# Expert tiles of an audio tower on one core: rows loaded in 32x32 blocks and transposed by VectorE instead of TensorE

## The chip, the cores and the metric

The kernel runs on one core of a Trainium2 chip. The metric is the device time of the whole program in microseconds (us), lower is better. TensorE is called PE below, VectorE DVE, ScalarE ACT, GpSimd POOL and SyncE SP. All arrays of this stage are float32.

## The reference, cut to what matters

```python
# token recurrence, then pooling over pairs of frames
z = [tanh(|core[0]| * X*X)]
for i in range(4):
    X = tanh(X @ W_in[i] + b_in[i])
    z.append(tanh((|core[i+1]| * X*X) @ W_out[i] + b_out[i]))
h = mean(z); h = mean over each two frames          # 64 x 187 rows of 128
# attention with 8 heads
h = h + attention(layernorm(h), Q, V)
# experts, one of 8 for each row, and a shared network
x = layernorm(h)
wts, idx = top_k(x @ gate_w.T, 1); comb = one_hot(idx) * softmax(wts)   # = 1 for the chosen one
g = silu(x @ w1[e].T) * (x @ w3[e].T)               # inner size 512
h = h + sum_e (g * comb) @ w2[e].T + gelu(x @ sw1.T) @ sw2.T
```

## The kernel before

Phase 1 runs over 32 pairs of sequences, in a software pipeline: recurrence, attention, second layer norm and the choice of an expert for each row. GpSimd scatters every normed row, with its number behind it (IDW = 132 floats), into `sorted_rows` in device memory, so that the rows of one expert lie together and each expert's list is filled up to a multiple of 128. VectorE works out a table: for each tile of 128 rows, where it lies (`tab_row`) and which expert's weights it needs (`tab_w`).

Between the phases come 32 dense blocks of 384 rows (DENSE = 32) for the shared network: `shared_up` and `shared_down` on PE, a GELU on ACT, an addition on DVE. In block FIRST_ROWS = 26 SP issues the loads of the first four tiles (BANKED = 4 buffers, `got`).

Phase 2 runs over 101 tiles (TILES). Tiles 0 to 7 and 88 to 100 are written out, tiles 8 to 87 are a loop with eight tiles in a turn (`tiles`). For each tile:
- SP loads its 128 rows with their numbers in one transfer (`load_rows`, L400 and L401). For tile t+4 it waits until GpSimd has cast the numbers of tile t and PE has transposed tile t (`more_rows`, L461).
- PE transposes the rows into PSUM (`rows_T`, L1247), ACT copies them to `xgT` (`xgT_copy`, L692; `xgT` lies in the memory of `xn`). `xgT` has two buffers.
- ACT and DVE copy the expert's w1 and w3 to fixed places (`up_copy`, L685 on ACT and L975 on DVE). Each reads its place from `tab_w` into a register first (L683, L973).
- PE multiplies both with `xgT` (`up`, L1263: four products of 128x128 for w1, four for w3; the trace has two records for each float32 product, thus x8 and x8). `up(t)` waits for `xgT` of tile t, for both weight copies, and for `hidden(t-2)`.
- ACT takes the tanh (`activate`, L699), DVE makes the gated value in two passes (`hidden`, L983 and L988; the second waits for the first by a semaphore).
- PE multiplies with w2 (`down`, the second half of its `step2`, L1275), DVE copies the result (L997), GpSimd casts the row numbers (`cast_ids`, L581) and adds the rows to the output in device memory by an indirect transfer (L587).

Each engine's order in a step t is written out by hand:
- PE: up(t+1), rows_T(t+2), down(t)
- ACT: up_copy(t+2), tanh of t+1, xgT_copy(t+2)
- DVE: up_copy(t+2), hidden(t+1), copy of the result of t
- GpSimd: cast_ids(t+1), add_to_out(t)

Ahead of step 0, PE does rows_T(0), the shared product of block 30, rows_T(1), that of block 31, and up(0). ACT does xgT_copy(0), up_copy(0), xgT_copy(1), up_copy(1) and the tanh of tile 0. DVE does up_copy(0), up_copy(1), the addition of the last dense block and hidden(0).

In the trace a tile's memory has the name under which it was made: `got` shows as z, `xgT` as xn, `half_tanh`, `gate_u` and `hidT` as sq, the w1 and w3 of all experts as wide.

Of the kernel before, what the change touches and what calls it, by code (L numbers as in the profile page):

```python
# [38 lines left out]
ACT = mybir.ActivationFunctionType  # L39
AX = mybir.AxisListType  # L40

D = 128
# [3 lines left out]
PAIRS = BATCH // 2  # L46
HALF = TOK
COLS = 2 * HALF
RT = -(-COLS // 128)
# [9 lines left out]
E = 8  # L59
# [4 lines left out]
REGION = CAP_TILES + 1  # L64
CAP = REGION * 128
IDW = D + 4
# [5 lines left out]
BANKED = 4  # L72
LISTED = 8
# [8 lines left out]
FIRST_ROWS = DENSE - 6  # L82
RES = 4


def wait(eng, sem, count):

    if not (isinstance(count, int) and count <= 0):
        eng.wait_ge(sem, count)


def wait_apart(eng, sem, count, met):


    if not isinstance(count, int):
        count = eng.to_reg(count)
        eng.wait_ge(met, 1)
    wait(eng, sem, count)
# [28 lines left out]
def has(tile):  # L127
    return not isinstance(tile, int) or 0 <= tile < TILES
# [17 lines left out]
def tower(nc, xT, w_in, b_in, w_out, b_out, core, q_w, v_w, gate_w, w1, w3, w2, sw1, sw2, out):  # L146
    ctx = ExitStack()
    with ctx:
# [23 lines left out]
        ident = sb("ident", [128, 128])  # L172
# [79 lines left out]
        tab_row = sb("tab_row", [1, TILES], I32)  # L252
        tab_w = sb("tab_w", [1, TILES], I32)

        tile_ids = [sb(f"tile_ids{i}", [128, 1], I32) for i in range(RES)]


        z_flat = [z[i][:, :, :].rearrange("p a n -> p (a n)") for i in range(LAYERS + 1)]
        got = [z_flat[i][:, 0:IDW] for i in range(BANKED)]
        xgT = [xn[:, i, :] for i in range(2)]  # L260
        res = [h_raw[:, i, :] for i in range(RT)] + [h_res[0][:, 0, :]]
        half_tanh, gate_u, *hidT = (
# [9 lines left out]
        pT0_ps, pT1_ps, pv_ps, d_ps = bank  # L272
# [12 lines left out]
        def mix_bank(a, u):  # L285

            return pT0_ps if isinstance(a, int) and a < 2 and u % 2 else mix_ps

        def mix_free(a, u):

# [28 lines left out]
        def probs_T_bank(n):  # L319
# [3 lines left out]
        sorted_rows = nc.dram_tensor("sorted_rows", (E * CAP + 128, IDW), F32, kind="Internal").ap()  # L323
# [3 lines left out]
        s = {n: sem(n) for n in (  # L327
            "mixer_weights", "biases", "core_loaded", "attn_weights", "expert_weights", "shared_weights",
            "filled", "dummy_rows",
            "gp_const", "dve_const", "core_ready",  # L330
            "xin_loaded", "x_squared", "mix_mm", "mix_act", "z0_act", "squared", "z_added", "pooled_ok",
            "hT_tr", "h_out", "stat1", "mean1", "var1_eps", "rstd1_ok", "xn_ok", "xn_tr", "xnT_ok",
            "qx_mm", "qx_ok", "xv_mm", "xv_ok", "h_kept",
            "score_mm", "max_ok", "exp_ok", "pT_tr", "pTA_ok", "pTB_ok", "pv_mm", "oT_ok", "oT_tr",
            "rden_ok", "attn_ok", "h2_ok", "stat2", "mean2", "var2_eps", "rstd2_ok", "xn2_ok",
# [2 lines left out]
            "next_ok", "ids_stepped", "ids_ok", "pad_ok", "padded",  # L338
            "table_step", "table_ok",
            "xn2T_stored", "up_weights", "sh_mm", "gelu_ok", "ysh_mm", "base_ok", "w1_ok", "w3_ok",  # L340
            "up_mm", "x_tr", "xgT_ok", "tanh_ok", "gate_ok", "hid_ok",
            "tile_ids_ok", "down_mm", "res_ok")}
        h2_stored = [sem(f"h2_stored{i}") for i in range(2)]
        xs_in = [sem(f"xs_in{i}") for i in range(XS)]
# [1 line left out]
        scattered = [sem(f"scattered{i}") for i in range(2)]  # L346
        base_stored = [sem(f"base_stored{i}") for i in range(BASES)]
        got_in = [sem(f"got_in{i}") for i in range(BANKED)]
# [6 lines left out]
        def _(sp):  # L355
# [42 lines left out]
            def load_rows(t, n):  # L398

                place_t = sp.value_load(tab_row[0:1, bass.ds(t, 1)], min_val=0, max_val=E * REGION)  # L400
                sp.dma_start(got[n % BANKED], sorted_rows[bass.ds(place_t * 128, 128), :]).then_inc(got_in[n % BANKED], 16)  # L401

            def step(it, par):
                a, d = it + 2, it - 1
# [56 lines left out]
            def more_rows(t, n, turn):  # L461
                if has(t + BANKED):
                    wait(sp, s["tile_ids_ok"], t + 1)
                    wait(sp, s["x_tr"], t + 1)
                    load_rows(t + BANKED, n)

            tiles(sp, more_rows)
# [6 lines left out]
        def _(gp):  # L474
# [101 lines left out]

            def cast_ids(t, n, turn):
                if has(t):
                    wait_apart(gp, got_in[n % BANKED], (turn * (LISTED // BANKED) + n // BANKED + 1) * 16, s["filled"])
                    wait_apart(gp, stored[n % RES], (turn * (LISTED // RES) + n // RES) * 16, s["filled"])  # L580
                    gp.tensor_copy(tile_ids[n % RES][:, :], got[n % BANKED][:, D:D + 1]).then_inc(s["tile_ids_ok"], 1)  # L581

            def add_to_out(t, n, turn):
                wait_apart(gp, s["tile_ids_ok"], t + 1, s["filled"])
# [13 lines left out]
        def _(act):  # L598
# [68 lines left out]
            iterations(act, step)  # L667


            for k in range(DENSE):  # L670
                if k >= 2:
                    act.wait_ge(s["ysh_mm"], k - 1)
                for c in range(NC):
                    act.wait_ge(s["sh_mm"], k * NC + c + 1)
                    act.activation(shared_of(k, c), sh_ps[c][:, 0:dense_cols(k)], ACT.Gelu).then_inc(s["gelu_ok"], 1)
# [9 lines left out]
                    act.activation(up_w[n % SLOTS][:, 0, :], w1_sb[:, bass.ds(w, INNER)], ACT.Copy)\  # L685
                       .then_inc(s["w1_ok"], 1)

            def xgT_copy(t, n):
                if has(t):
                    wait(act, s["x_tr"], t + 1)  # L690
                    wait(act, s["up_mm"], (t - 2) * 2 + 2)
                    act.activation(xgT[n % 2][:, :], pv_ps[:, 0:128], ACT.Copy).then_inc(s["xgT_ok"], 1)  # L692

            def activate(t, n):

# [5 lines left out]
            def step2(t, n, turn):  # L701
                up_copy(t + 2, n + 2)
                activate(t + 1, n + 1)
                xgT_copy(t + 2, n)

            xgT_copy(0, 0)
            up_copy(0, 0)
            xgT_copy(1, 1)
            up_copy(1, 1)
            activate(0, 0)  # L710
            tiles(act, step2)
# [3 lines left out]
        def _(dve):  # L715
# [124 lines left out]
            def add_shared(k):  # L840

                y = ysh_ps[k % 2]
                dve.wait_ge(base_in[k % BASES], (k // BASES + 1) * 16)
                dve.wait_ge(s["ysh_mm"], k + 1)
                if k < DENSE - 1:
                    sums, part = base[k % BASES], y[:, 0:PADDED].rearrange("p (t n) -> p t n", t=RT)
                else:
                    sums, part = base[k % BASES][0:LAST, 0, :], y[0:LAST, 0:D]
                dve.tensor_tensor(sums, sums, part, ALU.add).then_inc(s["base_ok"], 1)
# [73 lines left out]
            n = 0  # L923
# [46 lines left out]
            def up_copy(t, n):  # L970

                if has(t):
                    w = dve.value_load(tab_w[0:1, bass.ds(t, 1)], min_val=0, max_val=(E - 1) * INNER)  # L973
                    wait(dve, s["up_mm"], (t - SLOTS) * 2 + 2)
                    dve.tensor_copy(up_w[n % SLOTS][:, 1, :], w3_sb[:, bass.ds(w, INNER)]).then_inc(s["w3_ok"], 1)  # L975

            def hidden(t, n):

                if not has(t):
                    return  # L980
                wait(dve, s["hid_ok"], t)
                wait(dve, s["tanh_ok"], t + 1)
                dve.scalar_tensor_tensor(gate_u[:, :], half_tanh[:, :], 1.0, up_ps[n % 2][:, :], ALU.add, ALU.mult)\  # L983
                   .then_inc(s["gate_ok"], 1)
                wait(dve, s["gate_ok"], t + 1)
                wait(dve, s["up_mm"], t * 2 + 2)
                wait(dve, s["down_mm"], t - 1)
                dve.scalar_tensor_tensor(hidT[n % 2][:, :], gate_u[:, :], 0.5, up_ps[2 + n % 2][:, :], ALU.mult, ALU.mult)\  # L988
                   .then_inc(s["hid_ok"], 1)

            def step2(t, n, turn):
                up_copy(t + 2, n + 2)
                hidden(t + 1, n + 1)

                wait(dve, stored[n % RES], (turn * (LISTED // RES) + n // RES) * 16)
                wait(dve, s["down_mm"], t + 1)
                dve.tensor_copy(res[n % RES][:, :], y_ps[n % 2][:, 0:D])\  # L997
                   .then_inc(s["res_ok"], 1)

            up_copy(0, 0)  # L1000
            up_copy(1, 1)
            add_shared(DENSE - 1)
            hidden(0, 0)
            tiles(dve, step2)
# [3 lines left out]
        def _(pe):  # L1008
# [231 lines left out]
                if k < DENSE - 1:  # L1240
                    shared_down(k - 1)

            def rows_T(t, n, turn):
                if has(t):
                    pe.wait_ge(got_in[n % BANKED], (turn * (LISTED // BANKED) + n // BANKED + 1) * 16)
                    wait(pe, s["xgT_ok"], t)
                    pe.transpose(pv_ps[:, 0:128], got[n % BANKED][:, 0:D], ident[:, :]).then_inc(s["x_tr"], 1)  # L1247

            def up(t, n):

                if not has(t):
# [16 lines left out]
            def step2(t, n, turn):  # L1268
                up(t + 1, n + 1)
                w = pe.value_load(tab_w[0:1, bass.ds(t, 1)], min_val=0, max_val=(E - 1) * INNER)  # L1270
                rows_T(t + 2, n + 2, turn)
                wait(pe, s["res_ok"], t - 1)
                wait(pe, s["hid_ok"], t + 1)
                for c in range(NC):
                    m = pe.matmul(y_ps[n % 2][:, 0:D], hidT[n % 2][:, c * 128:c * 128 + 128],  # L1275
                                  w2_sb[:, bass.ds(w + c * 128, 128)], start=(c == 0), stop=(c == NC - 1))
                m.then_inc(s["down_mm"], 1)

            rows_T(0, 0, 0)
            shared_down(DENSE - 2)  # L1280
            rows_T(1, 1, 0)
            shared_down(DENSE - 1)
            pe.wait_ge(s["expert_weights"], 16)
            pe.wait_ge(s["table_ok"], 4)
# [42 lines left out]
```

## Time and profile before

| | us |
|---|---|
| median of 2 runs | 1582.6 (1582.54 to 1582.65) |
| the profiled execution | 1582.0 |
| its span, first to last instruction | 1580.2 |

| engine | busy us | share of the span |
|---|---|---|
| PE (matmul) | 1547.0 | 98% |
| DVE | 1031.3 | 65% |
| ACT | 931.6 | 59% |
| POOL | 875.1 | 55% |

The span is shorter than the time of its execution by what lies before the first and behind the last instruction. Busy time counts only work on data. Reading an address into a register, waiting, and issuing a transfer are done by an engine's sequencer and are not in it, though the engine does nothing else in that time unless earlier work still runs. Issues appear as SPq or ACTq. A row of the timeline gives start, length, engine, line, what is written and read, how often, and in brackets the idle time before it with what ended it. PEld is the weight load of a product; a float32 product has two.

### The profile page before, as it was taken

The numbers are of one execution on the slowest core, as the hardware profiler recorded it, in microseconds if no ns is written. First come the engines' busy times: TensorE is split into PE (matmuls) and PEld (weight loads), VectorE is DVE, ScalarE is ACT, GpSimd is POOL, SyncE is SP. The second block draws the span as 40 slices with busy tenths as digits, with TensorE's granted clock in tenths as the row PEclk, the third lists the DMA queues.
The fourth block names the chain that finished last, engine by engine and source line by source line (L and its number), as shares of the span: only waits on it lengthen the run. The fifth ranks groups of instructions, "written<-read, shape, count | busy, mean of one in ns | idle before, by whom it ended". The sixth has DMA issues, their size and how long they took to land.

```text
span 1580.2 us, 39761 instructions
## 1 busy us (share of the span) xinstructions
PE 1547.0 (98%) x11469; PEld 1285.6 (81%) x11470; DVE 1031.3 (65%) x2918; ACT 931.6 (59%) x2131; POOL 875.1 (55%) x1095
## 2 busy tenths in 40 slices
PE   6999999999999999999999999999999999999997
PEld 2688777788778788778878877888778799999997
DVE  2467777777777777777777777777430137777775
ACT  4566666666666666666666666665433345555553
POOL 6556666666566666566666566662220016666665
PEclk9999999999999999999999999999999999999999
DMA  3001000001100001100001100001274323333332
GB/s 126 11 15 41 26 26 29 26 24 34 34 24 24 29 24 34 34 24 24 29 24 31 37 24 24 28 18 56 62 234 145 108 65 47 47 48 48 47 47 28
DMA packets 87842, 71.59 MB, mean 45 GB/s; under 512 B 10081, under 2 KB 79201, under 8 KB 87649
## 3 DMA queue, kind: packets, MB, share of 16 engines
q1 hardware_dynamic: 69328, 57.48, 12.5%
q0 software_dynamic: 17872, 13.01, 5.7%
q8 instruction: 36, 0.59, 0.2%
q10 hardware_dynamic: 576, 0.27, 0.1%
q14 instruction: 30, 0.24, 0.1%
HBM read 39.28 MB, written 32.10 MB: 45 GB/s over the span
## 4 chain that ended last, share of the span: by engine, by line
PE 94%; DVE 2%; POOL 1%; issue 1%; ACT 1%; DMA 0%; POOLq 0%; SPq 0%; ACTq 0%; DVEq 0%
PE side_ps L1023 21%; PE score_ps L1084 15%; PE side_ps L1053 7%; PE bank L1263 6%; PE score_ps L1263 6%; PE bank L1171 5%; PE bank L1104 5%; PE side_ps L1054 3%; PE bank L1118 3%; PE bank L1275 3%; PE side_ps L1275 3%; PE score_ps L1155 3%; PE side_ps L1155 3%; PE bank L1122 2%; PE bank L1105 2%; PE bank L1028 2%
## 5 line engine op out<-in xcount | busy, mean ns | idle before, releaser
L511 POOL TENSOR_TENSOR sq<-xl 128x374 f32<-128x374 f32 x256 | 206.4, 810 | 226.1 <-ACT xl L615 225.5
L865 DVE TENSOR_REDUCE neg_max<-score_ps 128x2 f32<-128x374 f32 x378 | 204.7, 542 | 155.9 <-PE score_ps L1084 152.2
L1084 PE MATMUL score_ps<-xnT,wide 128*128 128x187 f32 x1512 | 305.3, 324 | 0.0
L1084 PEld LDWEIGHTS score_ps<-xnT,wide 128*128 128x128 f32 x1512 | 244.3, 188 | 38.8 <-issue 0.6
L1023 PE MATMUL side_ps<-sq,w_out_c 128*128 128x374 f32 x496 | 206.0, 497 | 5.9 <-POOL sq L511 5.0
L615 ACT ACTIVATE xl<-side_ps,b_in_sb 128x374 f32<-128x374 f32 x248 | 142.1, 573 | 115.8 <-PE side_ps L1023 114.1
L551 POOL TENSOR_TENSOR z_sum<-z_sum,z 128x374 f32<-128x374 f32 x192 | 185.2, 977 | 41.6 <-ACT z L615 41.6
L781 DVE COPY wide<-side_ps 128x374 f32<-128x374 f32 x256 | 139.6, 545 | 104.6 <-PE side_ps L1054 98.5
L615 ACT ACTIVATE z<-side_ps,b_out_sb 128x374 f32<-128x374 f32 x248 | 142.5, 575 | 102.0 <-PE side_ps L1023 102.0
L587 POOL DMA_INDIRECT out_rows<-h_raw,tile_ids x76 | 118.3, 1557 | 78.9 <-DVE h_raw L997 65.4
L650 ACT ACTIVATE wide<-score_ps,neg_max 128x187 f32<-128x187 f32 x378 | 136.5, 415 | 42.1 <-DVE neg_max L865 42.1
L1053 PE MATMUL side_ps<-xnT,q_sb 128*128 128x256 f32 x512 | 156.1, 386 | 3.0 <-DVE wide L781 2.4
L1023 PE MATMUL side_ps<-xl,w_in_sb 128*128 128x374 f32 x372 | 158.0, 506 | 0.5
L563 POOL DMA_INDIRECT sorted_rows<-rows,place_i x96 | 98.6, 1027 | 94.0 <-DVE place_i L827 53.9
L650 ACT ACTIVATE prob<-score_ps,neg_max 128x187 f32<-128x187 f32 (+1 forms) x378 | 136.4, 414 | 23.6 <-DVE neg_max L865 23.3
L581 POOL CAST tile_ids<-z 128x1 int32<-128x1 f32 x101 | 76.9, 762 | 125.7 <-DMA z<-sorted_rows 101.3
L625 ACT ACTIVATE pT<-bank 128x374 f32<-128x374 f32 x128 | 62.1, 485 | 105.0 <-PE bank L1105 104.9
L1053 PEld LDWEIGHTS side_ps<-xnT,q_sb 128*128 128x128 f32 x512 | 89.6, 190 | 41.7 <-DVE wide L781 9.9
L1054 PEld LDWEIGHTS side_ps<-xnT,q_sb 128*128 128x128 f32 x512 | 96.8, 189 | 13.7
L1263 PE MATMUL bank<-xn,up_w 128*128 128x128 f32 x808 | 106.8, 275 | 0.0
L1263 PE MATMUL score_ps<-xn,up_w 128*128 128x128 f32 x808 | 106.7, 275 | 0.0
L1263 PEld LDWEIGHTS bank<-xn,up_w 128*128 128x128 f32 x808 | 98.3, 192 | 0.2 <-issue 0.2
(174 smaller groups left out, 3261.1 us busy)
## 6 DMA issues: line engine op xcount, KB each, us to landing
xin<-in_xT SPq DMA_DIRECT2D x32, 374.0 KB, 3.1
z<-sorted_rows SPq DMA_DIRECT2D x101, 66.0 KB, 1.8
xn2T_store<-xn2T SPq DMA_DIRECT2D x32, 187.0 KB, 2.9
sq<-xn2T_store SPq DMA_DIRECT2D x31, 192.0 KB, 2.5
h_store<-rows SPq DMA_DIRECT2D x32, 128.0 KB
wide<-in_w SPq DMA_DIRECT2D x16, 256.0 KB, 3.7
w_sb<-in_w SPq DMA_DIRECT2D x1, 2048.0 KB, 9.3
h_store<-rows SPq DMA_DIRECT2D x32, 59.0 KB
```

The costliest lines, as they stand in the source:

```text
L511: gp.tensor_tensor(sq[i][:, h, :], xl[i][:, h, :], xl[i][:, h, :], ALU.mult).then_inc(s["squared"], 1)
L551: gp.tensor_tensor(z_sum[:, h, :], left[:, h, :], right[:, h, :], ALU.add)\
L587: gp.indirect_dma_start(out, bass.IndirectOffsetOnAxis(ap=tile_ids[n % RES][:, :], axis=0), res[n % RES][:, :], None, bounds_check=ROWS - ...
L615: act.activation(dst[:, h, :], mix_bank(a, u)[:, 0:FRAMES], ACT.Tanh, bias=bias[:, i:i + 1])\
L650: e = act.activation(prob[hp % 2][0:score_rows(n), row, half * HALF:half * HALF + TOK], scores_in(c, n)[:, t, :], ACT.Exp, bias=neg_max[0: ...
L781: dve.tensor_copy(qx[p][:, j // 2, :, HALF * (j % 2):HALF * (j % 2) + HALF], src).then_inc(s["qx_ok"], 1)
L865: dve.tensor_reduce(neg_max[0:score_rows(n), n % 4, :], scores_in(c, n), AX.X, ALU.max, negate=True)\
L1023: pe.matmul(mix_bank(a, u)[:, 0:FRAMES], w[:, i, :], rhs[:, h, :], start=True, stop=True)\
L1053: pe.matmul(out[:, :, main:main + 128], q_sb[:, j, :], mains_of(xnT[p][:, :]), start=True, stop=True)
L1054: pe.matmul(out[:, :, tail:tail + M1], q_sb[:, j, :], tails_of(xnT[p]).rearrange("p (b n) -> p b n", b=2), start=True, stop=True)\
L1084: v = pe.matmul(out[:, t, :], q, xnT[p][:, half * HALF:half * HALF + TOK], start=True, stop=True)
L1263: m = pe.matmul(up_ps[2 * i + n % 2][:, c * 128:c * 128 + 128], up_w[n % SLOTS][:, i, c * 128:c * 128 + 128], xgT[n % 2][:, :], start=True ...
```

## The change

A tile's rows are no longer transposed on PE. Four transfers bring them in block order: transfer i reads columns 32i to 32i+31 of all 128 rows and writes partitions 32i to 32i+31, so that partition 32i+b holds, for j = 0 to 3, the 32 values of row 32j+b. A transpose of each 32x32 block on DVE (`dve.transpose`) then gives the same `xgT` as before. Each transfer has 128 pieces of 128 bytes. SP issues blocks 0 and 1 and a fifth transfer with the row numbers (128 pieces of 16 bytes); ACT issues blocks 2 and 3, for which it reads the tile's place from `tab_row` itself. ACT issues those of the first four tiles in dense block FIRST_ROWS ahead of its GELUs, and those of tile t+4 at the end of its step t (`more_blocks`). The copy on ACT is gone. DVE transposes tile t+2 in its step t, between hidden(t+1) and the copy of the result, and tiles 0 and 1 behind its first two weight copies. The semaphore of a load now counts to 80 (five transfers of 16), and SP waits for `xgT_ok` instead of `x_tr`.

```diff
@@ places in memory, and the new helper
-        got = [z_flat[i][:, 0:IDW] for i in range(BANKED)]
+        got = [z_flat[i][:, 0:D] for i in range(BANKED)]
+        got_ids = [z_flat[i][:, D:IDW] for i in range(BANKED)]
...
+        def load_blocks(eng, part, n, blocks):
+
+            for i in blocks:
+                eng.dma_start(got[n % BANKED][32 * i:32 * i + 32, :].rearrange("p (j a) -> p j a", a=32),
+                              part[:, 32 * i:32 * i + 32].rearrange("(j b) a -> b j a", b=32))\
+                   .then_inc(got_in[n % BANKED], 16)
@@ SP
                 place_t = sp.value_load(tab_row[0:1, bass.ds(t, 1)], min_val=0, max_val=E * REGION)
-                sp.dma_start(got[n % BANKED], sorted_rows[bass.ds(place_t * 128, 128), :]).then_inc(got_in[n % BANKED], 16)
+                part = sorted_rows[bass.ds(place_t * 128, 128), :]
+                load_blocks(sp, part, n, (0, 1))
+                sp.dma_start(got_ids[n % BANKED], part[:, D:IDW]).then_inc(got_in[n % BANKED], 16)
...
                     wait(sp, s["tile_ids_ok"], t + 1)
-                    wait(sp, s["x_tr"], t + 1)
+                    wait(sp, s["xgT_ok"], t + 1)
                     load_rows(t + BANKED, n)
@@ POOL
-                    wait_apart(gp, got_in[n % BANKED], (turn * (LISTED // BANKED) + n // BANKED + 1) * 16, s["filled"])
+                    wait_apart(gp, got_in[n % BANKED], (turn * (LISTED // BANKED) + n // BANKED + 1) * 80, s["filled"])
...
-                    gp.tensor_copy(tile_ids[n % RES][:, :], got[n % BANKED][:, D:D + 1]).then_inc(s["tile_ids_ok"], 1)
+                    gp.tensor_copy(tile_ids[n % RES][:, :], got_ids[n % BANKED][:, 0:1]).then_inc(s["tile_ids_ok"], 1)
@@ ACT
+            def other_blocks(t, n):
+
+                place_t = act.value_load(tab_row[0:1, bass.ds(t, 1)], min_val=0, max_val=E * REGION)
+                load_blocks(act, sorted_rows[bass.ds(place_t * 128, 128), :], n, (2, 3))
+
             for k in range(DENSE):
+                if k == FIRST_ROWS:
...
+                    for t in range(BANKED):
+                        other_blocks(t, t)
...
-            def xgT_copy(t, n):
-                if has(t):
-                    wait(act, s["x_tr"], t + 1)
-                    wait(act, s["up_mm"], (t - 2) * 2 + 2)
-                    act.activation(xgT[n % 2][:, :], pv_ps[:, 0:128], ACT.Copy).then_inc(s["xgT_ok"], 1)
+            def more_blocks(t, n):
+
+                if has(t + BANKED):
+                    wait(act, s["xgT_ok"], t + 1)
+                    other_blocks(t + BANKED, n)
...
                 up_copy(t + 2, n + 2)
                 activate(t + 1, n + 1)
-                xgT_copy(t + 2, n)
-
-            xgT_copy(0, 0)
+                more_blocks(t, n)
+
             up_copy(0, 0)
-            xgT_copy(1, 1)
             up_copy(1, 1)
@@ DVE
+            def rows_T(t, n, turn):
+
+                if has(t):
+                    wait(dve, got_in[n % BANKED], (turn * (LISTED // BANKED) + n // BANKED + 1) * 80)
+                    wait(dve, s["up_mm"], (t - 2) * 2 + 2)
+                    dve.transpose(xgT[n % 2], got[n % BANKED]).then_inc(s["xgT_ok"], 1)
...
                 up_copy(t + 2, n + 2)
                 hidden(t + 1, n + 1)
+                rows_T(t + 2, n + 2, turn)
...
             up_copy(0, 0)
             up_copy(1, 1)
+            rows_T(0, 0, 0)
+            rows_T(1, 1, 0)
             add_shared(DENSE - 1)
@@ PE
-            def rows_T(t, n, turn):
-                if has(t):
-                    pe.wait_ge(got_in[n % BANKED], (turn * (LISTED // BANKED) + n // BANKED + 1) * 16)
-                    wait(pe, s["xgT_ok"], t)
-                    pe.transpose(pv_ps[:, 0:128], got[n % BANKED][:, 0:D], ident[:, :]).then_inc(s["x_tr"], 1)
...
-                rows_T(t + 2, n + 2, turn)
...
-            rows_T(0, 0, 0)
             shared_down(DENSE - 2)
-            rows_T(1, 1, 0)
             shared_down(DENSE - 1)
```

## Rows read from the trace of the kernel before

**Rows 1.** The page, part 1: busy us (share of the span) xinstructions.

```profile
PE 1547.0 (98%) x11469; PEld 1285.6 (81%) x11470; DVE 1031.3 (65%) x2918; ACT 931.6 (59%) x2131; POOL 875.1 (55%) x1095
```

**Rows 2.** By stretches: length, busy us (x) of each engine, granted clock, DMA, GB/s.

```profile
25.00:40.00 15.00, 9.24 (x29) 4.08 (x30) 4.93 (x11) 7.11 (x14) 11.87 (x15) 1.00 0.09 26
...
1260.00:1280.00 20.00, 20.00 (x123) 15.94 (x122) 2.22 (x4) 6.97 (x16) 0.19 (x1) 1.00 0.34 94
...
1290.00:1560.00 270.00, 270.00 (x2422) 270.00 (x2421) 193.54 (x388) 146.06 (x291) 169.20 (x193) 1.00 0.35 47
```

**Rows 3.** The chain in order of time, 1400 to 1408: start, us, what.

```profile
1403.31 0.11 PE bank L1247
1403.42 0.89 PE bank L1275 x8
```

**Rows 4.** Timeline of a tile in the loop, 1419 to 1426.

```profile
1420.19 0.28 ACT L692 ACTIVATE xn<-bank 128x128 f32<-128x128 f32 x1 [0.40 <-PE bank L1247]
...
1420.77 0.97 PEld L1263 LDWEIGHTS bank<-xn,up_w 128*128 128x128 f32 x8
...
1420.96 0.63 ACT L685 ACTIVATE up_w<-wide 128x512 f32 x1 [0.50 <-issue]
...
1421.98 0.60 ACT L699 ACTIVATE sq<-bank 128x512 f32<-128x512 f32 x1 [0.38 <-PE bank L1263]
...
1422.68 0.69 DVE L983 SCALAR_TENSOR_TENSOR sq<-sq,bank 128x512 f32<-128x512 f32 x1
...
1423.57 0.69 DVE L988 SCALAR_TENSOR_TENSOR sq<-sq,score_ps 128x512 f32<-128x512 f32 x1 [0.21 <-DVE sq L983]
...
1424.18 0.28 DVE L997 COPY h_res<-side_ps 128x128 f32<-128x128 f32 x1
```

**Rows 5.** Timelines of the first tiles and of the last up product.

```profile
1287.90 1.16 PE L1263 MATMUL bank<-xn,up_w 128*128 128x128 f32 x8
...
1288.78 0.43 DVE L975 COPY up_w<-wide 128x512 f32 x1 [0.33 <-issue]
...
1289.79 1.06 PE L1263 MATMUL bank<-xn,up_w 128*128 128x128 f32 x8
...
1294.38 0.69 DVE L983 SCALAR_TENSOR_TENSOR sq<-sq,bank 128x512 f32<-128x512 f32 x1 [0.41 <-ACT sq L699]
...
1295.10 0.69 DVE L988 SCALAR_TENSOR_TENSOR sq<-sq,score_ps 128x512 f32<-128x512 f32 x1
...
1565.92 1.06 PE L1263 MATMUL bank<-xn,up_w 128*128 128x128 f32 x8
```

**Rows 6.** Lines 716 and 892: duration ns min/median/max, first and last start, form.

```profile
L716 DVE MEMSET ones<- x1: 165/165/165, 0.9 to 0.9; 128x128 bf16 x1
...
L892 DVE TENSOR_SCALAR xn<-h_raw,mv,rstd x96: 334/340/1016, 35.6 to 1080.1; 128x128 f32<-128x128 f32 x96
```

**Rows 7.** Timeline, two places where PE waits for DVE.

```profile
724.18 0.54 DVE L781 COPY wide<-side_ps 128x374 f32<-128x374 f32 x1
724.77 0.30 PEld L1053 LDWEIGHTS side_ps<-xnT,q_sb 128*128 128x128 f32 x2 [0.21 <-DVE wide L781]
...
1568.43 0.69 DVE L988 SCALAR_TENSOR_TENSOR sq<-sq,score_ps 128x512 f32<-128x512 f32 x1
...
1569.45 0.97 PEld L1275 LDWEIGHTS bank<-w_sb,sq 128*128 128x128 f32 x8 [0.88 <-issue]
```

**Rows 8.** Issues: line 401 with its landing, then SP's timeline.

```profile
L401 SPq DMA_DIRECT2D z<-sorted_rows x101: 332/333/377, 1264.9 to 1558.7; - x101
...
DMA to landing us min/median/max: 1.7/1.8/3.3
...
1264.92 3.70 SPq L401 DMA_DIRECT2D z<-sorted_rows  x4
...
218.94 0.27 SPq L423 DMA_DIRECT2D h_store<-rows  x1
219.40 0.74 SPq L425 DMA_DIRECT2D xn2T_store<-xn2T  x1
```

## What I predict, and how the number follows

> **What bounds the kernel now.** I began with the page. PE is busy 98% of the span [rows 1]. That says only that PE sets the pace nearly everywhere, so I went on to the stage that the change touches. The table by stretches shows it: from 1290 to 1560 us, where the expert tiles run, PE has no idle time at all, while DVE is busy 193.5 of 270 us and ACT 146.1 [rows 2]. The chain in order of time then shows what a tile is made of on PE. Its pieces are eight records of 0.89 us three times over (up with w1, up with w3, down) and one piece of 0.11 us, the transpose of L1247 [rows 3]. 3 x 0.89 + 0.11 = 2.78 us for each tile. From the up product of tile 1 to that of tile 100 pass 1565.92 - 1289.79 = 276.1 us, which is 2.79 us a tile [rows 5], so nothing but PE is in that number.
>
> **What the change can win.** It takes one piece of 0.11 us from PE and one copy of 0.28 us (L692) from ACT [rows 3, 4]. If PE stayed the bound, the gain would be 101 x 0.11 = 11 us. The transpose lasts longer as a record, but PE streams it between its neighbours.
>
> **Where the transpose now stands.** The old transpose of tile t+2 lay in PE's step t between up(t+1) and down(t), and ACT copied it after the tanh of tile t+1. It needed nothing of DVE. The new one is third in DVE's step t, behind up_copy(t+2) and hidden(t+1). PE's next step begins with up(t+2), which waits for it. hidden(t+1) needs the products of up(t+1). So up(t+1), tanh(t+1), the two passes of hidden(t+1), the transpose of t+2 and up(t+2) are one closed ring, one turn for each tile. PE's down(t) is the only work beside it. The length of this ring is the new least time of a tile. Its links, in one tile of the timeline [rows 4]:
> - first weight load of up (1420.77) to the tanh (1421.98): 1.21 us
> - tanh: 0.60
> - its end (1422.58) to L983 (1422.68): 0.10
> - L983 to L988 (1423.57): 0.89, with the wait between them
> - L988 to the next DVE instruction, today L997 (1424.18): 0.61. L997 was ready early, so this is DVE's own pace, and the transpose takes its place.
> - the transpose itself, T
> - its end to PE's weight load: where PE waited for a DVE copy it began 0.05 us after the copy's end (724.72 to 724.77) [rows 7]
>
> Without T the sum is 3.46 us, already 0.67 over today's 2.79. In the first eight and last thirteen tiles, which lie outside the loop, L983 to L988 takes 0.72 (1294.38 to 1295.10) [rows 5]: 0.17 less.
>
> **T is not in the trace.** Below it is bounded by a memset of 128 columns, 0.165 us, above by L983's pass over 512 columns, 0.69 us [rows 4, 6]. The nearest rows have the same 128x128 floats: L997 with 0.28 us and L892, SBUF to SBUF with scalar operands, with 0.34 [rows 4, 6]. I take 0.32, near the latter as it reads SBUF. The reaction of PE also has a dearer row: after L988 ended at 1569.12 the weight load came at 1569.45, 0.33 us [rows 7]. That product has a computed weight address and up does not, so I keep 0.05 and leave 0.33 to the range.
>
> T has a price on a page. The Trainium skill (VectorE: DVE Perf Modes, section on the three transpose paths) gives 311 ns for a 128x128 bf16 transpose on VectorE, in 32x32 blocks only, and 390 ns for one on TensorE; by 311 ns the ring would be 3.77 us. By its two figures the move looks like a small gain. The chain shows why that is the wrong comparison here: TensorE's transpose holds up its path for 0.11 us [rows 3].
>
> **The sum.** Ring in the loop: 3.46 + 0.32 = 3.78 us; outside it 3.61. The ring closes 99 times (up(1) to up(100)), 80 of them in the loop: 80 x 3.78 + 19 x 3.61 = 371.0 us against 276.1, so +94.9.
> Start of the stage: rows_T(0) is now behind DVE's two weight copies, the second of which ends at 1288.78 + 0.43 = 1289.21 [rows 5]. With 0.32 and 0.05 the first up starts near 1289.6 where its first matmul started at 1287.90: +1.7.
> ACT's new block at k = FIRST_ROWS issues eight transfers in one go. Four loads of an address with one DMA each took SP 3.70 us, thus (3.70 - 0.33) / 3 = 1.12 each. A further DMA behind one costs about 0.57 (a gap of 0.19 between two issues, and 0.38 for an issue, an estimate a little over the plain 0.33, as the pattern has more pieces) [rows 8]. 4 x 1.69 = 6.8 us, before a GELU. ACT is busy 7.0 of 20 us there, so it idles about 3.4 us in each dense block of 5.3 [rows 2], and PE needs the GELU only in its next block. At most 3.4 us show; I take 0.5.
> Total: +94.9 + 1.7 + 0.5 = +97.1. The profiled execution took 1582.0 us (span 1580.2); it would be 1679.1. The median of the runs shown is 0.6 above it: **1680 us**.
>
> **What else gets work, and what hides it.** Costs here are zero only under the 3.78 us ring.
> ACT, per tile: wait 0.1, address and first DMA 1.12, second DMA 0.57, then the next tile's address to its copy 0.77 (L692 at 1420.19 to L685 at 1420.96, which includes reading tab_w), copy 0.63 [rows 4, 8]. These are 3.19 us. The tanh runs over the address read, so it adds only its start behind the copy, some 0.06. About 3.25 us, 0.5 under the ring. Behind the two DMAs stand the next w1 copy, needed a tile later, and the next tanh, which is in the ring. So each issue may cost 0.25 us more before it shows.
> SP: 1.12 + 2 x 0.57 = 2.3 us per tile, and nothing waits closely behind.
> DVE: 193.5 / 270 x 2.79 = 2.0 us busy per tile [rows 2], 2.3 with T, and with its waits still under 3.3.
> Landing: ACT issues tile t+4 after the tanh of t+1, its second DMA ends some 1.8 us later, and the transpose of t+4 comes 2.2 us after the tanh of t+3. Two turns of the ring (7.6 us) + 0.4 leave 8 us. The old load landed in 1.8 us, at most 3.3 [rows 8]. SP issues earlier still. GpSimd's cast now waits for all five transfers; it has the same time.
> The granted clock was 1.00 with PE busy 9.2 of 15 us [rows 2]; in the ring PE works 2.68 of 3.78 us, a larger share, so I leave it at the 2.4 GHz level.
>
> **Rivals.**
> A, *ACT's issues take over*. For: they are the only new work on an engine in the ring, and one issue on SP took 0.74 us [rows 8]. With 0.74 for each, ACT needs 3.25 + 2 x 0.36 = 3.97 us per tile: 99 x 0.19 = 19 us more, 1699. Against: the usual issue is 0.33. It decides from 0.64 us an issue.
> B, *the small pieces land late*. 512 pieces of 128 bytes replace 128 of 528. Landing must exceed 8 us to bind; at 9 us a turn would be (9 - 0.4) / 2 = 4.3 us, 1731. For: four times the pieces. Against: 1.8 us so far. The Trainium skill (DMA: Bandwidth & Descriptors, specifications) asks for transfers of at least 512 B for full rate, with a read-modify-write below, and that speaks for B; no row here has a load of this shape.
> C, *the ring is loose and ACT alone binds*: if the transpose came early enough, the bound would be 3.25 us: 99 x 0.46 = +46, with the 2 us at the start 1631. Against: the program order closes the ring in every tile.
> D, *not slower*: PE stays the bound, the transpose is ready before down(t) ends, and ACT's issues overlap its copies. Then only the 11 us go and the 2 us at the start come: 1574. It decides when the ring is under 2.68 us. For: DVE and ACT both have idle time today. Against: idle time does not shorten the ring, which is 3.46 without T.
>
> **Chances.** Forecast (ring, 1662 to 1718 by T and the reaction of PE) 0.84; A 0.08; B 0.03; C 0.02; D 0.03. Own bounds: T at 0.165 gives 99 x 0.155 = 15 us less, 1664; T at 0.69 gives 37 more, 1717; the dear reaction adds 28, and both ends together are unlikely. The range is 1660 to 1718, which also takes in A. A change of 2% (32 us) is about what a measurement of this kernel can tell from none. C, A, B and the forecast lie over it: slower 0.96. D is within 2%: 0.03. Faster by over 2% needs more than PE's transposes can give: 0.01.
>
> **What will show it.** In the profile after: PE has idle time of about 1.1 us before each L1263 block, ended by DVE's transpose; ups follow each other at 3.78 us; DVE's transpose starts 0.6 us after L988 and lasts about 0.3; ACT and SP issue inside the ring. ACT's tanh should start 1.2 us after the first weight load, as today; if it starts later, A holds. If DVE waits for a DMA before the transpose, B holds. If PE shows no idle time, the ring was misread. A fallen granted clock would make the ring longer than any number here.

## The result, and the profile after

| | before | after |
|---|---|---|
| median of 2 runs, us | 1582.6 | 1678.45 (1677.83 to 1679.08) |
| span of the profiled execution, us | 1580.2 | 1677.3 |
| ratio to before | | 1.0606, 95% interval 1.0575 to 1.0636 |

The change makes the kernel 6.1% slower. The forecast was 1680 us, with a range of 1660 to 1718.

In the kernel after, up is L1289 (L1263 before), down L1300 (L1275), tanh L723 (L699), the two passes of hidden L1012 and L1017 (L983, L988), the result copy L1027 (L997), the w1 and w3 copies L709 and L997 (L685, L975), a block's transfer L293, and the new transpose L1004.

The page (part 1) and the stretch of the expert tiles (length, then busy us of PE, PEld, DVE, ACT and POOL, granted clock, DMA share, GB/s), which answer to [rows 1] and [rows 2]:

```profile
PE 1565.3 (93%) x11368; PEld 1283.8 (77%) x11369; DVE 1052.0 (63%) x3019; ACT 902.8 (54%) x2030; POOL 873.9 (52%) x1095
...
1300.00:1640.00 340.00, 268.12 (x2187) 250.79 (x2187) 200.18 (x456) 111.34 (x182) 160.13 (x184) 1.00 0.34 35
```

PE had no idle time among the tiles; now it idles 72 of 340 us, at a granted clock of still 1.00. No other engine became busier in exchange: DVE is busy 59% of the stretch (72% in [rows 2]) and ACT 33% (54%). That is the mark of a chain that passes through several engines. One turn of it in the timeline (start, length, engine, line, and in brackets the idle time before with what ended it), to be read against [rows 4]:

```profile
1443.23 0.97 PEld L1289 LDWEIGHTS bank<-xn,up_w 128*128 128x128 f32 x8 [1.00 <-DVE xn L1004]
...
1444.43 0.60 ACT L723 ACTIVATE sq<-bank 128x512 f32<-128x512 f32 x1 [0.41 <-PE bank L1289]
...
1445.13 0.69 DVE L1012 SCALAR_TENSOR_TENSOR sq<-sq,bank 128x512 f32<-128x512 f32 x1 [0.83 <-ACT sq L723]
...
1446.01 0.69 DVE L1017 SCALAR_TENSOR_TENSOR sq<-sq,score_ps 128x512 f32<-128x512 f32 x1 [0.20 <-DVE sq L1012]
1446.62 0.30 DVE L1004 STREAM_TRANSPOSE xn<-z 128x128 f32<-128x128 f32 x1
...
1446.98 0.97 PEld L1289 LDWEIGHTS bank<-xn,up_w 128*128 128x128 f32 x8 [0.99 <-DVE xn L1004]
```

From weight load to weight load pass 3.75 us: 1.20 to the tanh, 0.60 + 0.10 to L1012, 0.88 to L1017, 0.61 to the transpose, 0.36 to the next weight load. Who waited for whom, between 1300 and 1640 us (total us, times, longest), and the transposes' own row (ns min/median/max):

```profile
DVE sq L1012 <- ACT sq L723: 112.2, 92, 1.4
PEld bank L1289 <- DVE xn L1004: 89.2, 91, 1.2
...
L1004 DVE STREAM_TRANSPOSE xn<-z x101: 268/304/305, 1292.0 to 1662.6; 128x128 f32<-128x128 f32 x101
```

PE waits for the transpose once in each tile, 0.98 us on average, and DVE waits 1.2 us for the tanh. DVE never waits for a transfer ahead of a transpose.

The start and the end of the stage, PE's timeline (compare [rows 5]):

```profile
1292.49 1.13 PE L1289 MATMUL bank<-xn,up_w 128*128 128x128 f32 x8 [1.77 <-issue]
...
1294.35 1.06 PE L1289 MATMUL bank<-xn,up_w 128*128 128x128 f32 x8
...
1662.92 1.16 PE L1289 MATMUL bank<-xn,up_w 128*128 128x128 f32 x8 [0.63 <-DVE xn L1004]
```

Tile 1 to tile 100 take 1662.92 - 1294.35 = 368.6 us against 276.1: +92.4. The first up starts 4.6 us later. Together they make 97.0 of the 97.1 us between the two spans.

### The profile page after: what moved, and what is told of

It is laid out like the page before. It is cut to its first block, busy times and chain, and to the rows that moved or that the text cites. A ratio compares the mean times of both kernels' runs of the same rounds, so it can differ in the third digit from the quotient of the medians.

```text
span 1677.3 us, 40999 instructions
## 1 busy us (share of the span) xinstructions
PE 1565.3 (93%) x11368; PEld 1283.8 (77%) x11369; DVE 1052.0 (63%) x3019; ACT 902.8 (54%) x2030; POOL 873.9 (52%) x1095
## 4 chain that ended last, share of the span: by engine, by line
PE 85%; DVE 4%; issue 3%; DVEq 2%; ACT 2%; POOL 1%; ACTq 1%; DMA 0%; POOLq 0%; SPq 0%
PE side_ps L1055 20%; PE score_ps L1116 14%; PE bank L1289 7%; PE side_ps L1085 7%; PE bank L1136 5%; PE bank L1203 5%; PE score_ps L1289 3%; PE side_ps L1086 3%; PE bank L1150 3%; PE side_ps L1300 3%; PE score_ps L1187 2%; PE side_ps L1187 2%; PE bank L1154 2%; PE bank L1137 2%; DVEq L995 2%
## 5 line engine op out<-in xcount | busy, mean ns | idle before, releaser
L1289 PE MATMUL bank<-xn,up_w 128*128 128x128 f32 x808 | 116.9, 288 | 78.9 <-DVE xn L1004 77.1
L1289 PEld LDWEIGHTS bank<-xn,up_w 128*128 128x128 f32 x808 | 97.8, 191 | 98.0 <-DVE xn L1004 96.0
L709 ACT ACTIVATE up_w<-wide 128x512 f32 x101 | 63.7, 630 | 184.8 <-issue 123.5
L1012 DVE SCALAR_TENSOR_TENSOR sq<-sq,bank 128x512 f32<-128x512 f32 x101 | 69.5, 688 | 122.7 <-ACT sq L723 122.7
L1085 PEld LDWEIGHTS side_ps<-xnT,q_sb 128*128 128x128 f32 x512 | 89.8, 190 | 41.5 <-DVE wide L803 9.8
```

The source lines that it names most:

```text
L1085: pe.matmul(out[:, :, main:main + 128], q_sb[:, j, :], mains_of(xnT[p][:, :]), start=True, stop=True)
L1289: m = pe.matmul(up_ps[2 * i + n % 2][:, c * 128:c * 128 + 128], up_w[n % SLOTS][:, i, c * 128:c * 128 + 128], xgT[n % 2][:, :], start=True ...
```

## The experiments

The theory: the ring up, tanh, hidden, transpose, up sets 3.75 us a tile, only because the transpose stands behind hidden(t+1). The rivals: the small transfers and ACT's issues set it, or a transpose on DVE is dear in any place. Times are medians, each beside the kernel before on the same chip.

**The transpose earlier**

```diff
                 up_copy(t + 2, n + 2)
-                hidden(t + 1, n + 1)
                 rows_T(t + 2, n + 2, turn)
+                hidden(t + 1, n + 1)
```

> The changed kernel, with one difference: DVE transposes tile t+2 before hidden(t+1) instead of behind it. Theory (the ring up, tanh, hidden, transpose, up of 3.75 us sets the time): the ring is open, and the longest engine order takes its place. That is ACT: in the profile of the changed kernel tanh to first issue 0.78, issue to issue 0.49, issue to w1 copy 1.0 to 1.18, copy to tanh 0.69, in sum 3.0 to 3.1 us per tile. 99 x 0.3 = 30 us more than before, and 3 to 5 us at the start: 1605 to 1630 us. Rival (the small transfers and their issue cost the time, the place of the transpose does not matter): 1670 to 1680 us, as the changed kernel.

Measured: 1574.7 us, ratio 0.9951 (0.9934 to 0.9967). Two lines exchanged take off 104 us, and the kernel is 0.5% faster than the one before: little, but the interval leaves 1 out. So the rival falls. The theory's own number falls too: ACT does not bind at 3.0 us. The stretch and the chain in order of time (start, us, what):

```profile
1300.00:1540.00 240.00, 240.00 (x2152) 240.00 (x2151) 197.96 (x449) 100.37 (x180) 157.13 (x180) 1.00 0.48 49
...
1441.93 0.89 PE bank L1289 x8
1442.83 0.89 PE score_ps L1289 x8
1443.72 0.89 PE side_ps L1300 x8
```

PE is full again, with three pieces of 0.89 us and none of 0.11: 2.68 us a tile. Why ACT fits under that shows in its timeline:

```profile
1445.70 0.63 ACT L709 ACTIVATE up_w<-wide 128x512 f32 x1 [2.00 <-PE bank L1289]
1446.23 0.58 ACT L723 ACTIVATE sq<-bank 128x512 f32<-128x512 f32 x1
1446.66 0.81 ACTq L293 DMA_DIRECT2D z<-sorted_rows  x2
1448.28 0.63 ACT L709 ACTIVATE up_w<-wide 128x512 f32 x1 [1.47 <-PE bank L1289]
```

From one w1 copy to the next pass only 2.58 us. The sequencer reads the address of the next load (L682, at 1446.0) and hands the tanh over (1446.23) while the copy still runs, which ends at 1446.33. The first issue comes 0.96 us after the start of the copy, ahead of the tanh's end. I had put copy, tanh and address in a row.

**All transfers from SP**: `load_blocks(sp, part, n, (0, 1, 2, 3))`, and ACT's two blocks of issues deleted, in the changed kernel.

> The changed kernel, with all five transfers of a tile issued by SP and none by ACT. Theory: the ring has no issue in it, and SP needs 0.1 + 0.72 + 5 x 0.49 = 3.3 us, under 3.75; no change but the 1 us that ACT's block of issues cost at the dense blocks: 1675 to 1680 us. Rival (ACT's issues set the time): the tile falls to what is left, 1600 to 1650 us.

Measured: 1676.2 us, ratio 1.0592 (1.0574 to 1.0609). Without ACT's issues the changed kernel is about 2 us shorter, which is less than its interval.

**The old load, the transpose late**

```diff
-                part = sorted_rows[bass.ds(place_t * 128, 128), :]
-                load_blocks(sp, part, n, (0, 1))
-                sp.dma_start(got_ids[n % BANKED], part[:, D:IDW]).then_inc(got_in[n % BANKED], 16)
+                sp.dma_start(z_flat[n % BANKED][:, 0:IDW], sorted_rows[bass.ds(place_t * 128, 128), :]).then_inc(got_in[n % BANKED], 16)
```

and no issue on ACT, waits of 16 instead of 80.

> The load of before (one transfer of 128 rows of 528 bytes from SP), with DVE's transpose in the place of the change. The rows come in plain order, so the blocks of the transposed tile lie in the wrong places: the expert's part of the output is not the reference's. Theory: the ring is the same, so 1673 to 1679 us without any small transfer. Rival (the loads cost the time): 1580 to 1600 us.

Measured: 1675.8 us, ratio 1.0593 (1.0575 to 1.0611). Without any small transfer the loss is all there. (This kernel, the next one and the one with the loads alone put the blocks of the transposed tile into the wrong places, as their expectations say, so only their times are used.) A turn in its timeline, weight load to weight load:

```profile
1440.55 0.97 PEld L1277 LDWEIGHTS bank<-xn,up_w 128*128 128x128 f32 x8 [1.00 <-DVE xn L992]
...
1443.94 0.30 DVE L992 STREAM_TRANSPOSE xn<-z 128x128 f32<-128x128 f32 x1
...
1444.30 0.97 PEld L1277 LDWEIGHTS bank<-xn,up_w 128*128 128x128 f32 x8 [0.99 <-DVE xn L992]
```

3.75 us, the same ring.

**The old load, the transpose early**: both edits above.

> The load of before and DVE's transpose ahead of hidden(t+1), so neither ring nor new issues; as in the run with the old load, the transposed blocks lie in the wrong places. Theory: PE is the bound again with 2.68 us per tile, or DVE, whose order needs 0.23 (transpose to next) + 0.61 + 0.9 + 0.34 to 0.56 + 0.43 to 0.6, 2.5 to 2.9 us. 1573 to 1590 us. Rival (a transpose on DVE is dear in any place): over 1600 us.

Measured: 1574.5 us, ratio 0.9947 (0.9930 to 0.9963), as with the new loads (1574.7). So once the ring is open, the new loads cost nothing that can be measured. They do cost DMA time. DMA queues from 1300 to 1540 us (packets, MB, share of the 16 engines), first with the new loads, early:

```profile
q1 hardware_dynamic: 38448, 3.12, 12.7%
q10 hardware_dynamic: 25805, 2.95, 9.5%
```

and with the old load, early:

```profile
q1 hardware_dynamic: 12816, 6.02, 11.1%
```

22.2% against 11.1% for the same 6 MB: twice the engine time for five times the packets, all of it hidden.

**The loads alone**: the kernel before, with the new loads and ACT's issues behind its copy of the transposed tile; the transpose stays on PE.

```diff
                 xgT_copy(t + 2, n)
+                more_blocks(t, n)
```

> The kernel of before with only the loads changed: four block transfers and one for the numbers, two of them issued by ACT at the end of its step; PE still transposes and ACT still copies. The rows lie in block order when PE transposes them, so the expert's part of the output is not the reference's. Theory: there is no ring through hidden, but ACT's order is longer than in the changed kernel, because its copy of the transposed tile stands between tanh and the issues and the read of the address is no longer under the tanh: copy to tanh 0.69, tanh to copy 0.66, copy to first issue 0.8, issue to issue 0.49, issue to next copy 1.0 to 1.2: 3.6 to 3.8 us per tile, 1660 to 1685 us. So this half alone would cost as much as the whole. Rival (ACT has enough idle time for the issues): 1583 to 1600 us.

Measured: 1607.7 us, ratio 1.0155 (1.0140 to 1.0171). That is between the two: this half is not free, but it costs 25 us and not 80 to 100. Tile 1 to tile 100 take 299.9 us, 3.03 each and not 3.6 to 3.8. The error is the same as above, the overlap on ACT. In the timeline the w1 copy at 1445.76 and the first issue at 1446.85 are 1.09 us apart, where the expectation had 0.69 + 0.66 + 0.8 = 2.15. In this kernel PE's first weight load of up waits for ACT's copy, L716:

```profile
L716 ACT ACTIVATE xn<-bank x93: 266/268/277, 1301.6 to 1578.9; 128x128 f32<-128x128 f32 x93
...
  PEld bank L1294: 17.7, 43
```

It waits in 43 of the 93 tiles of the stretch, 17.7 us in total. PE waits for no transfer there, so the loads do not land late. What else goes into the 25 us was not taken apart.

**A second transpose, ahead of the real one and behind it**

```diff
+                    dve.transpose(spare[:, n % 2, :], ident[:, :])
                     dve.transpose(xgT[n % 2], got[n % BANKED]).then_inc(s["xgT_ok"], 1)
```

> The changed kernel, with a second transpose of the same size (of the identity, into spare memory) on DVE just ahead of the real one. Theory: it stands in the ring, and the next DVE instruction starts 0.23 us after the start of a transpose, so 99 x 0.23 = +23 us: 1698 to 1706 us. Rival (the time is set by ACT or by the loads): DVE is busy under 2.4 of 3.75 us, so no more than 3 us.

> The changed kernel, with the second transpose just behind the real one. Theory: the same work, but outside the ring, in DVE's idle time: within 2 us of 1678. Rival (DVE's sum of work counts): +23 us as with the other place.

Measured: ahead 1698.2 us, 1.0731 (1.0715 to 1.0748); behind 1678.5 us, 1.0606 (1.0590 to 1.0622). The same work in idle DVE time costs 20 us in one place and nothing in the other. The real transpose starts 0.23 us after the extra one and is 0.034 shorter than alone (270 ns instead of 304), which gives about 0.2 x 99 = 19 us:

```profile
1440.94 0.30 DVE L1005 STREAM_TRANSPOSE spare<-ident 128x128 f32<-128x128 f32 x1
1441.17 0.27 DVE L1006 STREAM_TRANSPOSE xn<-z 128x128 f32<-128x128 f32 x1
```

**How full are SP and ACT once the ring is open?** Three blocks from SP and one from ACT, then one from SP and three from ACT, with the transpose early.

> The changed kernel with the transpose ahead of hidden(t+1), three of the four blocks and the numbers issued by SP, one block by ACT. Theory: no ring; ACT's order falls from 3.0 to 3.1 by 0.49 to 2.55 to 2.65 us, SP needs 0.1 + 0.72 + 4 x 0.49 = 2.8, DVE 2.5 to 2.9, PE 2.68. SP is the longest: 2.8 us per tile, 1583 to 1600 us, not faster than before by more than 5. Rival (ACT's order does not bind): the same as with two and two.

> The kernel with the early transpose, but three of the four blocks issued by ACT and one by SP. In the profile with two and two, ACT's sequencer is filled from copy to copy by 2.58 us of work (copy to address 0.27, address to first issue 0.69, issue to issue 0.49, issue to the next copy 1.13), just under PE's 2.68. Theory: a third issue lifts it to 3.07, and ACT becomes the bound: 1574.7 + 99 x 0.39 = 1613 us, 1605 to 1620. Rival (ACT's issues are hidden as long as its busy time is low, and here it is 42%): 1575 us.

Measured: 1594.1 us, 1.0072 (1.0058 to 1.0085), and 1621.0 us, 1.0239 (1.0223 to 1.0255). Each side becomes the bound with one transfer more. SP with four transfers, its timeline:

```profile
1443.05 1.32 SPq L293 DMA_DIRECT2D z<-sorted_rows  x3
1444.56 0.35 SPq L411 DMA_DIRECT2D z<-sorted_rows  x1
1445.83 1.32 SPq L293 DMA_DIRECT2D z<-sorted_rows  x3
...
1454.15 1.36 SPq L293 DMA_DIRECT2D z<-sorted_rows  x3
...
1457.72 1.35 SPq L293 DMA_DIRECT2D z<-sorted_rows  x3
```

Most tiles follow at 2.78 us. Once in each turn of the loop, which is eight tiles, one takes longer, here 3.57 us (1454.15 to 1457.72). Eight tiles take 23.2 us (row numbers issued at 1444.56 and at 1467.72), thus 2.90 each, 0.22 over PE's 2.68. Tile 1 to tile 100 take 285.8 us, against 265.6 with two and two. DVE now waits for transfers, 27.9 us between 1300 and 1560. ACT with three, in its timeline:

```profile
1449.74 0.63 ACT L709 ACTIVATE up_w<-wide 128x512 f32 x1 [2.34 <-PE score_ps L1289]
...
1452.94 0.63 ACT L709 ACTIVATE up_w<-wide 128x512 f32 x1 [2.08 <-PE score_ps L1289]
...
1455.98 0.63 ACT L709 ACTIVATE up_w<-wide 128x512 f32 x1 [1.92 <-PE score_ps L1289]
...
1459.01 0.63 ACT L709 ACTIVATE up_w<-wide 128x512 f32 x1 [1.91 <-PE score_ps L1289]
```

3.03 us from copy to copy, 0.45 over the 2.58 with two; the expectation had 3.07. Yet the kernel is 8 us above its middle value (1613), because the expectation took the shortest step for all. Three of the eight steps of a turn are longer (3.15, 3.45 and, above, 3.20 us), so that eight tiles take 25.0 us (copy at 1424.76 to copy at 1449.74), 3.12 each. Tile 1 to tile 100 take 308.2 us, 42.6 more than with two and two, and tile 1 starts 3.2 us later; twelve issues instead of eight now stand ahead of a GELU at the dense blocks. ACT is busy for 99.6 of 280 us, 36%, and is the bound.

**The best version**: transpose early, SP issues all blocks of the first four tiles, and DVE transposes tiles 0 and 1 ahead of the addition of the last but one dense block. Only this last part is shown:

```diff
             for k in range(len(ADDED) + 1, DENSE - 1):
+                if k == DENSE - 2:
+                    rows_T(0, 0, 0)
+                    rows_T(1, 1, 0)
                 add_shared(k)
...
             up_copy(1, 1)
-            rows_T(0, 0, 0)
-            rows_T(1, 1, 0)
```

> The kernel with the transpose ahead of hidden(t+1), and a start without new waits: DVE transposes tiles 0 and 1 ahead of the addition of the last but one dense block, and SP issues all blocks of the first four tiles, so that ACT has no block of issues between its GELUs. Theory: the tile stays at PE's 2.68 us; the 1.7 us by which the first up came late and the 0.9 us that ACT's block cost the dense blocks go: 1571 to 1573.5 us, the fastest of all, about 0.7% under the kernel before. Rival (the start is covered anyway): 1574.7 us, as with the early transpose alone.

> The kernel with the early transpose once more, beside the one with the better start: 1573.5 to 1576 us, and a tighter interval against the kernel before, all of it under 1.

Measured: 1571.9 us, ratio 0.9935 (0.9922 to 0.9949), beside 1574.4 us, 0.9949 (0.9936 to 0.9963), for the early transpose alone; the slowest run of the one (1573.3) is under the fastest of the other (1573.8). The first up is back where it was in the kernel before:

```profile
1287.90 1.16 PE L1281 MATMUL bank<-xn,up_w 128*128 128x128 f32 x8
```

The gain of 10.6 us over the kernel before is what PE's 101 transposes of 0.11 us took, 11 us.

## Why the prediction was right, and where it missed

**The ring, +94.9 us: +92.4.** Its links came as they were read from the rows of before: 1.20 (1.21), 0.70 (0.70), 0.88 (0.89), 0.61 (0.61). The transpose has 0.304 us (0.32 taken) and PE's reaction is 0.06 (0.05). The mechanism is the forecast one: the early transpose, without this ring, takes the whole loss away. The term "T", for which no row stood in the trace, was 0.016 us too long, and rounding of the links did the rest. The Trainium skill's 311 ns (VectorE: DVE Perf Modes, the three transpose paths), given there for bf16, agrees with 304 ns for float32 here. The 390 ns that the same page has for TensorE did not enter: with the transpose off PE a tile gains the 0.11 us by which it held PE up, as the best version shows.

**The start, +2.2 us: +4.6.** Two additions on DVE, in the kernel before and then after. ACT's issues begin at 1257.5, and only the second addition waits longer for it:

```profile
1262.28 0.56 DVE L849 TENSOR_TENSOR z_sum<-z_sum,bank 128x384 f32<-128x384 f32 x1 [4.71 <-PE bank L1171]
1267.54 0.56 DVE L849 TENSOR_TENSOR pooled<-pooled,bank 128x384 f32<-128x384 f32 x1 [4.70 <-PE bank L1171]
```

```profile
1264.34 0.56 DVE L871 TENSOR_TENSOR z_sum<-z_sum,bank 128x384 f32<-128x384 f32 x1 [4.71 <-PE bank L1203]
1270.45 0.56 DVE L871 TENSOR_TENSOR pooled<-pooled,bank 128x384 f32<-128x384 f32 x1 [5.56 <-PE bank L1203]
```

2.06 us were there before the changed part ran (one addition earlier, at 1257.02 and 1259.08, too), 2.91 behind ACT's issues, 4.59 at the first up. So ACT's block cost 0.85 (0.5 taken) and the later transposes 1.68 (1.7 taken). The kernel with the old load and the late transpose, which has no block on ACT, confirms the latter: 27.30 us from the first of these additions to the first up (1262.75 to 1290.05), against 25.62 before. The 2.06 us are scatter from ahead of the changed part: that addition lies at 1261.86 in the kernel with the second transpose ahead, and at 1264.38 in the one with the early transpose. That the forecast +97.1 us is also the measured difference of the profiled executions is therefore luck in its last digits: 2.4 us too little at the start, nearly all of it this scatter, made up for the 2.5 us by which the ring was too long.

**What else gets work.** The prediction gave ACT 3.25 us per tile and a reserve of 0.25 us per issue. This step failed, in its sum and its overlap. ACT's order takes 2.58 us, as the run with the early transpose shows. The step added the w1 copy's 0.63 us to the reading of the address, as if the sequencer waited for the copy to end, and the rows of before did not show otherwise, since there a wait on PE always followed the tanh. The ring was so long that the error changed nothing in the forecast.

**The rivals.** A (ACT's issues take over): not in this kernel; all transfers from SP changed it by 2 us. The usual issue on ACT has 0.33 us. B (late landing): DVE never waited for a transfer. The rule that transfers want 512 B (the Trainium skill, DMA: Bandwidth & Descriptors, specifications) is borne out at most in DMA time, 22.2% against 11.1%, with five times the packets, and none of it was on the path. C was priced wrongly: had the ring been loose, the kernel would have been at 1574.7 us and not at 1631. D, "not slower", gave 1574 us with this mechanism, and that is what opening the ring gives; the changed kernel just does not open it. D also asked that ACT's issues overlap its copies. With the early transpose they do.

## What to carry to other kernels

When a step moves to another engine, look first at what stands ahead of it in that engine's order, and follow the waits until they come back to their start: the length of that loop is the least time of a turn, however idle the engines are. A step that needs nothing of its neighbours goes ahead of the work that waits longest; here the exchange of two calls was worth 104 us of 1678. An engine's busy share says little of how full its order is: ACT at 42% was a single issue away from being the bound, and at 36% it was the bound. So count address reads and issues from start to start, over a whole turn of the loop.

## What the runs showed of the hardware that I had not expected

- ACT's sequencer did not wait for its datapath. With the tanh's inputs ready, it read the address and handed the tanh over while the copy of 0.63 us ran, and issued the first transfer 0.96 us after the copy's start. Copy, tanh, two address reads and two issues took 2.58 us in all.
- DVE's next instruction starts 0.23 us after the start of a transpose that lasts 0.30 (the second transpose ahead), while PE's weight load came 0.06 us after its end (1446.92 to 1446.98).
- 128 pieces of 128 bytes are issued as fast as 128 of 528: 0.33 us on ACT, against the 0.33 of [rows 8] on SP.
- A gap ahead of the first up can cost clock, and does not always. With all transfers from SP, PE idled 1.77 us there; the granted clock was then 0.69 from 1290 to 1292.5 us and 0.63 from 1292.5 to 1295, and the second up product took 1.91 us instead of 1.06. In the changed kernel the same gap of 1.77 us left it at 1.00. What decides between the two was not found.
